# Row numbers subtracted on the way out of PSUM: an embedding tower whose one-hot columns are compared with a constant

## The chip, the cores and the metric

The kernel runs on one core of a Trainium2 chip. The time is that of the device for one execution, in microseconds; less is better. A core has five engines with a queue of instructions each: TensorE (PE in the rows, its weight loads PEld), VectorE (DVE), ScalarE (ACT), GpSimd (POOL) and SyncE (SP). They wait for each other by semaphores only.

## The reference

27 embedding tables of 1,000 to 125,000 rows of 128 numbers; a batch of 2048 samples with one id for each table. All pairs of a sample's 27 rows are multiplied out, the 351 products and 16 dense numbers go through three layers:

```python
e = jnp.stack([tbl_0[ids[:, 0]], ..., tbl_26[ids[:, 26]]], axis=1)      # 2048 x 27 x 128
dot = jnp.einsum('bnd,bmd->bnm', e, e)
z = dot.reshape(2048, 27 * 27)[:, idx]                                  # the 351 pairs i < j
h = jnp.concatenate([z, dense_ctx], axis=1)
h = jnp.maximum(h @ W_top1 + b_top1, 0.0)                               # 367 -> 512
h = jnp.maximum(h @ W_top2 + b_top2, 0.0)                               # 512 -> 256
y = h @ W_top3                                                          # 256 -> 1
```

## The kernel before

The batch is cut into 16 tiles of 128 samples; four tiles are a macro step, and half a macro step, 256 samples, is what the small layers and the one-hot work handle at a time.

A tile's embedding rows come in two ways. **Gathers:** GpSimd fetches the rows of 20 tables straight from memory, one indirect DMA for each table and tile, 320 in all, in a plain loop (line 438). Two buffers for tiles take turns (`emb`, with the ids in `ids_now`); a tile's gathers may start once VectorE has copied its ids (line 738, "the tile is opened"), which it does two tiles ahead. TensorE turns the gathered rows (line 485), ScalarE copies them into `emb_t`.

**One-hot units:** seven tables of 1000 rows are kept on the core, as two parts (`tab_hi`, `tab_lo`) with 125 partitions of 8 rows: table row 8p + k lies on partition p in column block k. A unit looks up 256 ids in one table. TensorE spreads the ids over all partitions into PSUM (line 454), ScalarE copies them to SBUF as fp16 (`idsb`, line 632), VectorE makes eight columns of ones, one for each k, by comparing the ids with partition p's row number 8p + k (`rowid`, line 759), and TensorE multiplies the two parts of the table by each column and adds up (lines 472 and 474). There are 56 units, so 448 such comparisons. A column of the next unit may overwrite that of the current one as soon as TensorE has used it; `idsb` has two buffers, and ids are spread two units ahead.

During the first seven units the tables are loaded: ScalarE casts a table to the high part (line 620), VectorE subtracts it for the low part (line 805), one of each ahead of a unit's copy of ids and columns.

Around this run the products of pairs (line 501, out by VectorE and ScalarE, lines 767 and 661), their turning and the layers of the half macro step before. The order of the steps is a list made once (`PRO` for the first units, then `FIRST`, `BODY`, `LAST`, `TAIL`), which TensorE, ScalarE and VectorE all follow; GpSimd runs by itself.

Of the kernel before, what the change touches and what calls it, by code (L numbers as in the profile page):

```python
# [5 lines left out]
def dlrm_tower(nc, dense_ctx, ids, tables, w_top1, b_top1, w_top2, b_top2, w_top3, out):  # L6
# [16 lines left out]
    fp32 = mybir.dt.float32  # L23
# [4 lines left out]
    ACT = mybir.ActivationFunctionType  # L28

    P = 128  # L30
# [23 lines left out]
    KT = 8  # L54
    RP = tables[ONEHOT[0]].shape[0] // KT
# [149 lines left out]
    with ctx:  # L205
        def sb(name, shape, dt):
            return ctx.enter_context(nc.sbuf_tensor(name, shape, dt))

        def sem(name):
            return ctx.enter_context(nc.semaphore(name))  # L210
# [2 lines left out]
        ids_now = sb("ids_now", [P, NS, NF], i32)  # L213
        ids16 = sb("ids16", [P, T, NO], fp16)
        idsb = sb("idsb", [P, 2, HALF], fp16)
        rowid = sb("rowid", [P, KT], fp32)
        ident = sb("ident", [P, P], fp32)
        ident16 = sb("ident16", [P, P], fp16)
        emb = sb("emb", [P, NS, NG, D], fp32)
# [3 lines left out]
        onehot = sb("onehot", [P, KT, HALF], f32r)  # L223
# [29 lines left out]
        ids_ps = ctx.enter_context(nc.psum_tensor("ids_ps", [P, HALF], fp32))  # L253
# [15 lines left out]
        rowid_done = sem("rowid_done")  # L269
# [7 lines left out]
        ids_out = sem("ids_out")  # L277
# [39 lines left out]
        def wait(engine, semaphore, count):  # L317

            if not isinstance(count, int) or count > 0:
                engine.wait_ge(semaphore, count)  # L320
# [100 lines left out]

        @block.gpsimd
        def _(pool):
            nc.gpsimd.iota(rowid[0:RP, :], [[1, KT]], base=0, channel_multiplier=KT,
                           allow_small_or_imprecise_dtypes=True).then_inc(rowid_done, 1)
            pool.wait_ge(ident_zero, 1)
            nc.gpsimd.affine_select(out=ident[:, :], in_=ident[:, :], compare_op=ALU.not_equal, fill=1.0, base=0,
                                    pattern=[[-1, P]], channel_multiplier=1).then_inc(ident_done, 1)

            with pool.Fori(1, NM * T // NS + 1) as opened:  # L430
                for slot in range(NS):

                    pool.wait_ge(ids_in, 16)

                    pool.wait_ge(tile_open[slot], opened)
                    for b, feats in enumerate(BATCHES):
                        for f in feats:
                            nc.gpsimd.indirect_dma_start(  # L438
                                out=emb[:, slot, SLOT[f], :], out_offset=None, in_=tables[f],
                                in_offset=bass.IndirectOffsetOnAxis(ap=ids_now[:, slot, f:f + 1], axis=0),  # L440
                            ).then_inc(gathered[slot][b], 16)
# [169 lines left out]
        def _(act):  # L611
# [11 lines left out]
            def copy_ids(ph, m, step):  # L623
                u = step[1]
                if ph is PRO and u < U + NO:
                    table_high(u - U)

                act.wait_ge(ids_full, U * m + u + 1)
                if ph is not PRO or u >= U + 2:

                    act.wait_ge(onehot_full, KT * (U * m + u - 1))
                nc.scalar.copy(idsb[:, u % 2, :], ids_ps[:, :]).then_inc(ids_out, 1)  # L632

            def onehot_out(ph, m, step):
                u = step[1]
# [65 lines left out]
            def run(ph, m):  # L701
                for step in ph.steps:
                    if step[0] == "ids":
                        copy_ids(ph, m, step)
                    elif step[0] == "onehot":
                        onehot_out(ph, m, step)
                    elif step[0] == "rows":
                        rows_out(ph, m, step)
                    elif step[0] == "dots":
                        dots_out(m, step)  # L710
                        if ph is FIRST and step[2] == NQ - 1 and step[1] < len(W_PARTS):
                            weights_high(step[1])
                    elif step[0] == "turn":
                        if ph is FIRST and step[1] == 1:

                            act.wait_ge(w_lo_done, len(W_PARTS))
                        if step[1] % 2 == 1:
                            turned_dots_out(act, nc.scalar.copy, ph, m, step)
                    else:
                        mlp_out(m - 1, step, main, 2 * (m - 1) + step[1])  # L720

            run(PRO, -1)

            act.wait_ge(weights_in, 16 * 2)
# [8 lines left out]
        def _(dve):  # L733
# [17 lines left out]
            def columns(ph, m, u):  # L751
                if ph is PRO and u < U + NO:
                    table_low(u - U)

                dve.wait_ge(ids_out, U * m + u + 1)
                for k in range(KT):

                    wait(dve, onehot_used, KT * (U * m + u - 1) + k + 1)
                    nc.vector.tensor_scalar(onehot[0:RP, k, :], idsb[0:RP, u % 2, :], rowid[0:RP, k:k + 1],  # L759
                                            None, ALU.is_equal).then_inc(onehot_full, 1)  # L760

            def dots_out(m, step):
# [70 lines left out]
            dve.wait_ge(ident_done, 1)  # L833
            nc.vector.tensor_copy(ident16[:, :], ident[:, :]).then_inc(ident16_done, 1)  # L834
            nc.vector.memset(emb_t[:, :, :, NF:ROW], 0.0).then_inc(pads_done, 1)
            dve.wait_ge(rowid_done, 1)
            run(PRO, -1)

            dve.wait_ge(lo_done, NO)
# [31 lines left out]
```

## Time and profile before

| | |
|---|---|
| time, median of 3 runs | 447.01 us (446.7 to 451.27) |
| span of the profiled execution | 445.1 us; its own whole time is not listed apart, the median is 1.9 us above its span |
| busy: TensorE, VectorE, ScalarE, GpSimd | 389.4, 273.7, 255.8, 305.1 us |
| granted TensorE clock, mean | 0.965 of full speed |

The rows further down are from that one execution. Times in them are microseconds from the start of the span, unless marked ns. In the timeline a row gives start, duration, engine, line, operation, the names it writes and reads, and in brackets the idle time in front of it and what ended that. Neighbouring instructions of one kind are merged, with their count behind an x. In the line views stand the shortest, the median and the longest duration in ns, then the first and the last start.

### The profile page before, as it was taken

The numbers are of one execution on the slowest core, as the hardware profiler recorded it, in microseconds if no ns is written. First come the engines' busy times: TensorE is split into PE (matmuls) and PEld (weight loads), VectorE is DVE, ScalarE is ACT, GpSimd is POOL, SyncE is SP. The second block draws the span as 40 slices with busy tenths as digits, with TensorE's granted clock in tenths as the row PEclk, the third lists the DMA queues.
The fourth block names the chain that finished last, engine by engine and source line by source line (L and its number), as shares of the span: only waits on it lengthen the run. The fifth ranks groups of instructions, "written<-read, shape, count | busy, mean of one in ns | idle before, by whom it ended". The sixth has DMA issues, their size and how long they took to land.

```text
span 445.1 us, 9298 instructions
## 1 busy us (share of the span) xinstructions
PE 389.4 (87%) x3016; PEld 357.6 (80%) x3016; DVE 273.7 (62%) x872; ACT 255.8 (57%) x587; POOL 305.1 (69%) x326
## 2 busy tenths in 40 slices
PE   2878889887969999899968899999999887698996
PEld 2767878786969888898968899798989886596885
DVE  6999667775847665773845856573777660150640
ACT  3446665756565665657553664756676654356543
POOL 5777777777777777777777777777777777773000
PEclk9999999999999999999986999999999999588999
DMA  7741223222212121222222222221122212221000
GB/s 202 199 121 53 55 69 85 70 55 55 54 51 53 55 55 53 58 55 54 52 52 55 53 54 53 56 54 52 49 54 55 55 53 55 56 54 31 2 1 0
DMA packets 16046, 26.67 MB, mean 60 GB/s; under 512 B 9135, under 2 KB 9647, under 8 KB 16010
## 3 DMA queue, kind: packets, MB, share of 16 engines
q0 software_dynamic: 10240, 20.99, 18.0%
q1 hardware_dynamic: 5226, 5.23, 4.4%
q8 instruction: 19, 0.31, 0.3%
q14 instruction: 17, 0.14, 0.1%
q10 hardware_dynamic: 544, 0.00, 0.1%
HBM read 26.19 MB, written 0.01 MB: 59 GB/s over the span
## 4 chain that ended last, share of the span: by engine, by line
POOL 61%; issue 22%; PE 13%; DMA 2%; DVE 1%; POOLq 0%; ACT 0%; DVEq 0%
POOL emb L438 61%; PE dot_ps L501 4%; DMA emb<-in_tbl_dram,ids_now 1%; PE turned L474 1%; PE turned L472 1%; PE turned L485 1%; PE turned L540 1%; PE turned L542 1%; PE turned L541 1%; DMA ids_sb<-in_ids_dram 1%; PE h_ps L540 0%; PE h_ps L576 0%; PE z_ps L541 0%; PE z_ps L540 0%; PE h_ps L541 0%
## 5 line engine op out<-in xcount | busy, mean ns | idle before, releaser
L438 POOL DMA_INDIRECT emb<-in_tbl_dram,ids_now x320 | 304.5, 952 | 99.9 <-issue 97.0
L759 DVE TENSOR_SCALAR onehot<-idsb,rowid 125x256 fp32r<-125x256 f16 x448 | 141.1, 384 | 40.6 <-PE turned L474 39.2
L501 PE MATMUL dot_ps<-emb_t 128*128 128x104 f32 x1024 | 132.5, 286 | 3.1 <-DVE dots L767 1.8
L501 PEld LDWEIGHTS dot_ps<-emb_t 128*128 128x128 f32 x1024 | 126.1, 200 | 8.7 <-DVE dots L767 1.9
L472 PE MATMUL turned<-onehot,tab_hi 125*128 125x256 f32 x448 | 121.4, 306 | 11.6 <-DVE onehot L759 9.1
L767 DVE COPY dots<-dot_ps 32x104 f32<-32x104 f32 x256 | 84.2, 329 | 51.1 <-PE dot_ps L501 48.6
L474 PE MATMUL turned<-onehot,tab_lo 125*128 125x256 f32 x448 | 114.8, 289 | 0.0
L661 ACT COPY dots<-dot_ps 32x104 f32<-32x104 f32 x256 | 85.0, 332 | 48.2 <-PE dot_ps L501 46.5
L472 PEld LDWEIGHTS turned<-onehot,tab_hi 125*128 125x128 f32 x448 | 88.4, 197 | 18.5 <-issue 10.8
L654 ACT COPY emb_t<-turned 128x512 f32<-128x512 f32 x80 | 80.2, 1082 | 19.3 <-PE turned L485 18.9
L474 PEld LDWEIGHTS turned<-onehot,tab_lo 125*128 125x128 f32 x448 | 88.8, 198 | 0.0
L639 ACT COPY emb_t<-turned 128x256 f32<-128x256 f32 x56 | 34.5, 616 | 76.2 <-PE turned L474 76.2
L485 PE MATMUL turned<-ident,emb 128*128 128x128 f32 x320 | 48.1, 281 | 24.5 <-DMA emb<-in_tbl_dram,ids_now 18.0
L485 PEld LDWEIGHTS turned<-ident,emb 128*128 128x128 f32 x320 | 35.2, 142 | 33.7 <-DMA emb<-in_tbl_dram,ids_now 15.5
L780 DVE TENSOR_TENSOR z_lo<-z_ps,z_hi 128x256 fp32r<-128x256 f32 (+1 forms) x21 | 8.3, 419 | 26.1 <-ACT z_hi L671 26.0
L632 ACT CAST idsb<-ids_ps 128x256 f16<-128x256 f32 x56 | 23.2, 415 | 0.0
L454 PE MATMUL ids_ps<-ident,ids 128*128 128x128 f16 x112 | 16.6, 231 | 6.9 <-DVE ident L834 3.9
L540 PE MATMUL h_ps<-z_hi,w_hi 128*128 128x256 f32 (+1 forms) x42 | 12.9, 308 | 3.2 <-DVE z_lo L780 3.2
L786 DVE SCALAR_TENSOR_TENSOR h_lo<-h_ps,h_hi 128x256 fp32r<-128x256 f32 x14 | 5.9, 425 | 15.3 <-ACT h_hi L677 15.3
L454 PEld LDWEIGHTS ids_ps<-ident,ids 128*128 128x128 f16 x112 | 6.6, 101 | 9.7 <-DVE ident L834 3.9
L517 PE MATMUL z_ps<-ident,dots 128*128 128x128 f32 x94 | 12.8, 275 | 0.8 <-DVE dots L767 0.8
L540 PE MATMUL z_ps<-z_hi,w_hi 128*128 128x256 f32 (+1 forms) x42 | 11.9, 284 | 0.0
(75 smaller groups left out, 333.5 us busy)
## 6 DMA issues: line engine op xcount, KB each, us to landing
emb<-in_tbl_dram,ids_now POOLq DMA_INDIRECT x320
dots<-in_tbl_dram SPq DMA_DIRECT2D x7, 448.0 KB
z<-in_W_top_dram SPq DMA_DIRECT2D x2, 512.0 KB
dots<-in_tbl_dram SPq DMA_DIRECT2D x7, 52.0 KB
z<-in_dense_ctx_dram SPq DMA_DIRECT2D x16, 8.0 KB
z<-in_W_top_dram SPq DMA_DIRECT2D x1, 222.0 KB
ids_sb<-in_ids_dram SPq DMA_DIRECT2D x1, 162.0 KB, 3.9
out_dram<-h SPq DMA_DIRECT2D x7, 1.0 KB
```

Of the source, the lines that this page charges most:

```text
L438: nc.gpsimd.indirect_dma_start(out=emb[:, slot, SLOT[f], :], out_offset=None, in_=tables[f], in_offset=bass.IndirectOffsetOnAxis(ap=ids_no ...
L454: last = nc.tensor.matmul(ids_ps[:, t * P:(t + 1) * P], ids16[:, 2 * half + t, n:n + 1].to_broadcast([P, P]), ident16[:, :], start=True, s ...
L472: nc.tensor.matmul(bank[:, 0:HALF], tab_hi[0:RP, n, k, :], onehot[0:RP, k, :], start=(k == 0), stop=False)
L474: nc.tensor.matmul(bank[:, 0:HALF], tab_lo[0:RP, n, k, :], onehot[0:RP, k, :], start=False, stop=(k == KT - 1)).then_inc(onehot_used, 1)
L485: last = nc.tensor.transpose(turned[ph.bank(step)][:, q * P:(q + 1) * P], emb[:, t % NS, SLOT[f], :], ident[:, :])
L501: last = nc.tensor.matmul(dot_ps[q % 2][:, g * S * NJ:(g + 1) * S * NJ].rearrange("p (s j) -> p s j", j=NJ), four.rearrange("d s f -> d (s ...
L540: nc.tensor.matmul(bank, w_hi, x_hi, start=first, stop=False)
L639: nc.scalar.copy(emb_t[:, 2 * half:2 * half + 2, :, ONEHOT[n]], turned[ph.bank(step)][:, 0:HALF].rearrange("d (t p) -> d t p", t=2)).then_ ...
L654: nc.scalar.copy(dst, src).then_inc(turned_out, 1)
L661: last = nc.scalar.copy(*own_dots(t, q, s))
L759: nc.vector.tensor_scalar(onehot[0:RP, k, :], idsb[0:RP, u % 2, :], rowid[0:RP, k:k + 1], None, ALU.is_equal).then_inc(onehot_full, 1)
L767: last = nc.vector.tensor_copy(*own_dots(t, q, s))
```

## The change

`rowid` becomes one number per partition, -8p. It is added as the spread ids leave PSUM: ScalarE's copy becomes an activation, Identity, with `rowid` as bias, so that `idsb` holds id - 8p. The comparison of column k then takes the constant k in place of an operand with one number per partition. The wait for `rowid` moves from VectorE to ScalarE. The multiplications stay as they are.

```diff
-        rowid = sb("rowid", [P, KT], fp32)
+        rowid = sb("rowid", [P, 1], fp32)
...
-            nc.gpsimd.iota(rowid[0:RP, :], [[1, KT]], base=0, channel_multiplier=KT,
+            nc.gpsimd.iota(rowid[:, :], [[0, 1]], base=0, channel_multiplier=-KT,
                            allow_small_or_imprecise_dtypes=True).then_inc(rowid_done, 1)
...
-                nc.scalar.copy(idsb[:, u % 2, :], ids_ps[:, :]).then_inc(ids_out, 1)
+                nc.scalar.activation(idsb[:, u % 2, :], ids_ps[:, :], ACT.Identity, bias=rowid[:, 0:1]).then_inc(ids_out, 1)
...
+            act.wait_ge(rowid_done, 1)
             run(PRO, -1)
...
-                    nc.vector.tensor_scalar(onehot[0:RP, k, :], idsb[0:RP, u % 2, :], rowid[0:RP, k:k + 1],
+                    nc.vector.tensor_scalar(onehot[0:RP, k, :], idsb[0:RP, u % 2, :], float(k),
                                             None, ALU.is_equal).then_inc(onehot_full, 1)
...
             nc.vector.memset(emb_t[:, :, :, NF:ROW], 0.0).then_inc(pads_done, 1)
-            dve.wait_ge(rowid_done, 1)
             run(PRO, -1)
```

What the added wait does to ScalarE's first instructions does not show in the diff. Before, with the semaphores that each waits for (`raw_in0` is the DMA of the first table, `ids_full` the spread ids):

```order
L614 DMA b<-in_b_top_dram 128x2x1
L620 ACT_TABLE_LOAD
L620 CAST tab_hi<-dots 125x1024 [waits raw_in0]
L632 CAST idsb<-ids_ps 128x256 [waits ids_full]
L620 CAST tab_hi<-dots 125x1024 [waits raw_in1]
```

And after, the same stretch of ScalarE:

```order
L614 DMA b<-in_b_top_dram 128x2x1
L620 ACT_TABLE_LOAD [waits raw_in0]
L620 CAST tab_hi<-dots 125x1024 [waits rowid_done]
L632 ACTIVATE idsb<-ids_ps,rowid 128x256 [waits ids_full]
L620 CAST tab_hi<-dots 125x1024 [waits raw_in1]
```

The wait for the first table's DMA now stands on the load of ScalarE's function table, ahead of the cast, and the cast waits for `rowid`. VectorE's first subtraction and columns, before (`hi_done` is the cast of the table, `onehot_used` a column that TensorE has used):

```order
L835 MEMSET emb_t 128x512x5
L805 TENSOR_TENSOR tab_lo<-dots,tab_hi 125x1024 [waits hi_done,rowid_done]
L759 TENSOR_SCALAR onehot<-idsb,rowid 125x256 [waits ids_out]
L759 TENSOR_SCALAR onehot<-idsb,rowid 125x256 x7
L805 TENSOR_TENSOR tab_lo<-dots,tab_hi 125x1024 [waits hi_done]
```

And after:

```order
L836 MEMSET emb_t 128x512x5
L806 TENSOR_TENSOR tab_lo<-dots,tab_hi 125x1024 [waits hi_done]
L760 TENSOR_SCALAR onehot<-idsb 125x256 [waits ids_out]
L760 TENSOR_SCALAR onehot<-idsb 125x256 x7
L806 TENSOR_TENSOR tab_lo<-dots,tab_hi 125x1024 [waits hi_done]
```

VectorE's instructions keep their places; a wait is gone, and the comparisons read one operand less.

## Rows read from the trace of the kernel before

**Rows 1.** The page: its head, and part 4, the chain by engine.
```profile
span 445.1 us, 9298 instructions
...
POOL 61%; issue 22%; PE 13%; DMA 2%; DVE 1%; POOLq 0%; ACT 0%; DVEq 0%
```

**Rows 2.** By line: page part 5, then line views (ns min/median/max, first to last start).
```profile
L438 POOL DMA_INDIRECT emb<-in_tbl_dram,ids_now x320 | 304.5, 952 | 99.9 <-issue 97.0
...
L438 POOL DMA_INDIRECT emb<-in_tbl_dram,ids_now x320: 943/947/1703, 4.1 to 404.9; - x160
...
L759 DVE TENSOR_SCALAR onehot<-idsb,rowid x448: 333/344/556, 8.3 to 360.4; 125x256 fp32r<-125x256 f16 x150
```

**Rows 3.** Timeline: start us, us; the third tile's ids opened, its first gather.
```profile
46.22 0.18 DVE L738 COPY ids_now<-ids_sb 128x27 int32<-128x27 int32 x1
...
54.50 1.70 POOL L438 DMA_INDIRECT emb<-in_tbl_dram,ids_now  x1 [0.30 <-issue]
```

**Rows 4.** Timeline: the last gather, and TensorE turning its rows.
```profile
404.95 0.94 POOL L438 DMA_INDIRECT emb<-in_tbl_dram,ids_now  x1 [0.30 <-issue]
...
407.53 0.66 PE L485 MATMUL turned<-ident,emb 128*128 128x128 f32 x4 [1.90 <-DMA emb<-in_tbl_dram,ids_now]
```

**Rows 5.** Timeline of VectorE's start: copies, casts, the first subtraction.
```profile
3.03 0.26 DVE L738 COPY ids_now<-ids_sb 128x27 int32<-128x27 int32 x2 [2.01 <-DMA ids_sb<-in_ids_dram]
3.21 0.52 DVE L746 CAST ids<-ids_sb 128x6 f16<-128x6 int32 x6
...
7.11 1.23 DVE L805 TENSOR_TENSOR tab_lo<-dots,tab_hi 125x1024 fp32r<-125x1024 f32 x1 [0.58 <-ACT tab_hi L620]
```

**Rows 6.** ScalarE: timeline of its start, then line views of Relu with and without bias.
```profile
1.75 1.28 ACT L620 ACT_TABLE_LOAD   x1 [1.75 <-issue]
5.96 1.04 ACT L620 CAST tab_hi<-dots 125x1024 fp32r<-125x1024 f32 x1 [2.93 <-DMA dots<-in_tbl_dram]
...
L684 ACT ACTIVATE h<-h_ps,b x7: 474/475/475, 171.0 to 437.0; 128x256 f32<-128x256 f32 x7
...
L677 ACT ACTIVATE h_hi<-h_ps x14: 384/384/436, 151.6 to 431.9; 128x256 fp32r<-128x256 f32 x14
```

**Rows 7.** Timeline: forty columns of ones, and one gather with the columns beside it.
```profile
30.65 12.65 DVE L759 TENSOR_SCALAR onehot<-idsb,rowid 125x256 fp32r<-125x256 f16 x40
...
33.23 0.95 POOL L438 DMA_INDIRECT emb<-in_tbl_dram,ids_now  x1 [0.30 <-issue]
...
33.48 0.34 DVE L759 TENSOR_SCALAR onehot<-idsb,rowid 125x256 fp32r<-125x256 f16 x1
33.74 0.55 DVE L759 TENSOR_SCALAR onehot<-idsb,rowid 125x256 fp32r<-125x256 f16 x1
34.21 0.34 DVE L759 TENSOR_SCALAR onehot<-idsb,rowid 125x256 fp32r<-125x256 f16 x1
```

**Rows 8.** Timeline: VectorE instructions that run across a gather's start, each with its gather.
```profile
11.89 0.40 DVE L759 TENSOR_SCALAR onehot<-idsb,rowid 125x256 fp32r<-125x256 f16 x1
11.96 0.95 POOL L438 DMA_INDIRECT emb<-in_tbl_dram,ids_now  x1 [0.30 <-issue]
...
29.46 1.27 DVE L805 TENSOR_TENSOR tab_lo<-dots,tab_hi 125x1024 fp32r<-125x1024 f32 x1
29.47 0.95 POOL L438 DMA_INDIRECT emb<-in_tbl_dram,ids_now  x1 [0.31 <-issue]
...
54.16 1.22 DVE L795 TENSOR_TENSOR w_lo<-z,w_hi 128x1024 fp32r<-128x1024 f32 x1 [1.11 <-ACT w_hi L699]
...
182.96 0.35 DVE L759 TENSOR_SCALAR onehot<-idsb,rowid 125x256 fp32r<-125x256 f16 x1 [0.36 <-PE turned L474]
183.07 1.05 POOL L438 DMA_INDIRECT emb<-in_tbl_dram,ids_now  x1 [0.30 <-issue]
```

**Rows 9.** Timeline: two successive products of a one-hot unit on TensorE.
```profile
12.84 0.28 PE L474 MATMUL turned<-onehot,tab_lo 125*128 125x256 f32 x1
12.96 0.28 PE L472 MATMUL turned<-onehot,tab_hi 125*128 125x256 f32 x1
```

## Prediction

> **What bounds the kernel now.** I read the page first: its chain of work that ended last gives 61% of the span to GpSimd's gathers and 22% to "issue", the short pause in front of each of them [rows 1]. So next come the gathers themselves [rows 2]: 320 of them, median 0.947 us, with 97.0 us of pauses between them, 0.304 each, and so one gather every 1.251 us without a break, from 4.1 to 405.9 us. 320 x 1.251 is 400.4 us of the 401.8 that they take. Nothing holds them up from above: the third tile's ids are opened by 46.40 us and its first gather starts only at 54.50, 8.1 us later [rows 3]. Behind them the kernel needs 39.2 us: TensorE stands idle 1.9 us for the last gather's rows, turns them at 407.53 and runs the last products to 445.1 [rows 1, 4]. The last column of ones is written at 360.4 us [rows 2], so what the change makes cheaper has no part in those 39 us. What counts is whether gathers get longer or shorter: each nanosecond there arrives at the end.
>
> **The parts that cost nothing.** GpSimd's iota gets smaller; the first gather waits for ids that VectorE copies by 3.29 us, not for it [rows 5]. The wait for the row numbers leaves VectorE and goes to ScalarE; the iota is the first thing that GpSimd does, and waits for nobody. But there it sits in front of the first table's cast, and the order of instructions shows what that moves: the wait for the first table's DMA now stands on ScalarE's load of its function table. Before, this load ran at 1.75 us for 1.28 us while that DMA was under way, and the cast began at 5.96 [rows 6]; now the load begins there and the cast 1.28 us later. Behind it queue the first copy of ids, VectorE's first subtraction and columns, and TensorE's first unit. The cover is the 8.1 us before the third tile's first gather; cost 0, and 1.3 us if the cover were gone.
>
> The copy of ids becomes an activation with a per-partition bias. Relu with such a bias takes 0.475 us, Relu without 0.384, both 256 wide from PSUM [rows 6]: 0.09 more, for 448 / 8 = 56 copies 5.1 us of ScalarE. It is two units ahead of its reader, and ScalarE is idle two fifths of the time; the 1.9 us that TensorE waits for the last gather would take up a late rest. Cost 0; less than 0 it can't be.
>
> **The columns.** 448 comparisons lose their operand of one number per partition. Back to back they start 0.26 us apart (33.48 to 33.74 [rows 7]). What would they need without it? Short copies and casts of 27 and 6 elements start 0.09 and 0.07 apart (two copies end 0.26 after the first's start, six casts 0.52, one alone takes about 0.17 [rows 5]), so the fixed part is 0.07. A subtraction of 1024 elements is followed by the next instruction after 1.19 us (29.46 to 30.65 [rows 7, 8]), of which 0.04 is a hold, its record being 1.27 and not 1.23 [rows 5]; less 0.07 that is 1.08, or 1.05 ns an element. 256 elements at that rate would alone be 0.27, more than the measured spacing: the comparison handles two elements in that time, 0.133, and with 0.07 it comes to 0.205. The remaining 0.057 I give to fetching the operand. Bounds: 0.205 if all of it goes, 0.262 if none does. I take 0.205, since copies, casts and subtraction agree on the fixed part. That saves VectorE 448 x 0.057 = 25 us, none of it on the path.
>
> By the Trainium skill (Vector Engine (DVE) Microarchitecture Reference, section 5.2) a built-in operation pays about 75 ns beside its elements; that would make the spacing 0.208 and the sum less than 0.5 us larger; the casts' 0.07 agrees with it.
>
> **What the columns do to the gathers.** Two things in the rows. First, a gather is lengthened by a VectorE instruction that runs across its start, by the time that this instruction's end lies more than 0.13 us after the gather's start: the subtraction of 54.16 ends 0.88 after the start of the gather at 54.50, which takes 1.70 in place of 0.947, 0.75 more [rows 3, 8]; the comparison of 182.96 ends 0.24 after its gather's start and costs 0.10 [rows 8]. A comparison that starts only 0.07 before the gather loses the race: at 11.89 it is itself stretched to 0.40, and the gather is not [rows 8]. As a comparison lasts 0.35, it does harm when it starts between 0.22 and some 0.085 before a gather, a window of 0.133, as wide as its elements take. Second, in its second half a gather holds a comparison back: the one of 33.74 takes 0.55, and the next starts at 34.21, 0.27 before the following gather [rows 7].
>
> Now the steps by 0.26. After such a hold the comparisons start 0.27 and 0.01 before the gather, one on each side of the window. That is why a stream of forty columns runs beside ten gathers with none over 0.95, and why all excess over the median, (952 - 947) ns x 320 = 1.6 us [rows 2], is half that one subtraction: columns cost at most 0.85 us now. **Steps of 0.205 break this.** The record shrinks to 0.29, the window to 0.162 to 0.03 before the gather; the starts are 0.27 and 0.065 before it, and 0.065 is inside. The gather is lengthened by 0.287 - 0.065 - 0.13 = 0.09 us, and since the hold moves with the gather, so is each following one in the stream.
>
> How many? A unit of eight columns takes 8 x 0.205 and one hold of 0.21, 1.85 us, and so covers 1.48 gather starts. The first finds it at any phase: 0.133 / 0.205 x half of 0.133 = 0.043. The rest, 0.48, costs 0.09 each: 0.086 for a unit, 56 x 0.086 = 4.8 us. Then the six subtractions between units in the first 30 us. Today a unit with its subtraction lasts three gathers (from 11.89 to 30.65 are five such units, 3.75 each), so each starts like that of 29.46, 0.01 before a gather, which goes unharmed [rows 8]. After the change four columns follow the held one (starting 0.27 before the gather) and the subtraction starts at -0.27 + 4 x 0.205 = 0.55, ends 1.23 later at 1.78; the next gather, itself moved by 0.09, starts at 1.34, and is lengthened by 1.78 - 1.34 - 0.13 = 0.31. Six times, 1.9 us (bounds: 0 as now, 1.07 each).
>
> Sum: 4.8 + 1.9 - 0.85 of today's = 5.9, say **6 us slower**. The profiled span is 445.1, 1.9 under the median of 447.01; I put the difference on the median: **453 us**. Low end of this case: TensorE, which frees a column every 0.236 us (two products 0.118 apart [rows 9]), sets the spacing everywhere; then only chance phases hurt, 0.133 / 0.236 x 0.067 x 56 x 1.48 = 3.1, with no subtraction + 2.2: 449.2. I don't take it, as after a hold VectorE is 0.2 us behind and catches up at its own pace. High end: every one of the 83 starts pays the full 0.133 and each subtraction 1.07: 11.0 + 6.4 - 0.85 = 16.6, 463.6.
>
> A mechanism that would go much further: VectorE keeps the gather out for whole instructions and from one to the next. Then each start in a unit waits for the unit's end, on average 0.8 us: 83 x 0.8 = 66, 513 us. Forty columns beside gathers of 0.95 speak against it [rows 7]. The Trainium skill (SBUF — State Buffer, Who interferes with whom) states that a VectorE instruction which uses two ports, and a GpSimd one, lock each other out for the whole instruction. That there is such a lock the rows bear out; that it lasts the whole instruction they don't, as 0.35 long records every 0.26 us would then leave no gap.
>
> **Rivals.** *Nothing happens*: the 0.057 is not the operand's fetch but the comparison's own, spacing and phases stay: 447.0, or 446.2 if the columns' 0.85 vanish. For it: no row shows a comparison with a constant. Against: the fixed part of three other operations. *Columns get cheaper, gathers hardly suffer*: the steps fall outside the window, above 0.225 or under 0.16 us, or TensorE's pace rules: 449.2. *Faster by over 1%*, 4.5 us, has no source in the rows: all excess of the gathers is 1.6 us (445.4 if it all went), and the 39 us behind them hold no comparison. *Whole-instruction lock*: above.
>
> **Chances.** Forecast 0.56, nothing 0.26, cheaper but harmless 0.13, lock 0.01; 0.04 for a gain that I don't see. Over 1% (4.5 us, about what a measurement tells here) slower: 0.50 of the forecast and the lock, 0.51; within: nothing, harmless, and 0.06 at the forecast's low end, 0.45; faster 0.04. The range runs from 446, under "nothing", to 460, which leaves out the upper quarter of the forecast's bounds.
>
> **What would show it.** Comparisons 0.20 to 0.21 apart and 0.29 long; ScalarE's copy of ids 0.09 longer; the first cast at 7.2; a gather mean near 0.97 instead of 0.952 with the median still 0.947, and many between 1.0 and 1.08; subtractions with gathers of 1.2 beside them; the last gather some 6 us later, the 39 us behind it unchanged. I am wrong if the spacing stays at 0.26, or if it falls and the gathers stay at 0.952.

## The result, and the profile after

The changed kernel takes 456.17 us (median of 3 runs, 454.16 to 457.19) against 447.01 before; ratio 1.0171, 95% interval 1.0109 to 1.0232 (the ratio is formed from all the runs; the two medians alone would give 1.0205). In time the interval is 4.9 to 10.4 us, so the forecast of 6 lies within it, and what sets the measured loss apart from the forecast is read from the trace. The profiled execution has a span of 455.3 us, 10.2 more than that of before.

The page and the line views answer to [rows 1, 2] (the line views give shortest, median and longest in ns, then first and last start):

```profile
span 455.3 us, 9298 instructions
...
POOL 55%; issue 20%; PE 17%; DVE 3%; DMA 3%; ACT 2%; POOLq 0%; SPq 0%; DVEq 0%; ACTq 0%
...
L438 POOL DMA_INDIRECT emb<-in_tbl_dram,ids_now x320 | 313.5, 980 | 99.9 <-issue 96.6
L760 DVE TENSOR_SCALAR onehot<-idsb 125x256 fp32r<-125x256 f16 x448 | 108.3, 305 | 58.1 <-PE turned L474 55.6
```
```profile
L438 POOL DMA_INDIRECT emb<-in_tbl_dram,ids_now x320: 940/947/3916, 4.1 to 413.9; - x160
...
L760 DVE TENSOR_SCALAR onehot<-idsb x448: 273/282/547, 9.9 to 369.0; 125x256 fp32r<-125x256 f16 x150
...
L632 ACT ACTIVATE idsb<-ids_ps,rowid x56: 457/469/486, 8.6 to 356.7; 128x256 f16<-128x256 f32 x56
```

The gathers are still the chain, the pauses between them are what they were, and their median is the same 947 ns. Their sum is 9.0 us larger (313.5 - 304.5), with one that lasts 3.9 us. The comparisons are shorter, and VectorE is busy for 241.2 us instead of 273.7. So VectorE works less and the kernel is slower. One gather in the middle of a stream of columns, with the columns beside it, each in a row of its own (start and duration in us), answers to [rows 7]:

```profile
53.94 0.28 DVE L760 TENSOR_SCALAR onehot<-idsb 125x256 fp32r<-125x256 f16 x1
54.01 1.03 POOL L438 DMA_INDIRECT emb<-in_tbl_dram,ids_now  x1 [0.31 <-issue]
54.15 0.28 DVE L760 TENSOR_SCALAR onehot<-idsb 125x256 fp32r<-125x256 f16 x1
...
54.75 0.41 DVE L760 TENSOR_SCALAR onehot<-idsb 125x256 fp32r<-125x256 f16 x1
55.08 0.28 DVE L760 TENSOR_SCALAR onehot<-idsb 125x256 fp32r<-125x256 f16 x1
55.27 0.28 DVE L760 TENSOR_SCALAR onehot<-idsb 125x256 fp32r<-125x256 f16 x1
55.35 1.02 POOL L438 DMA_INDIRECT emb<-in_tbl_dram,ids_now  x1 [0.30 <-issue]
```

The columns step by 0.20. The gather holds one (0.41), the next two start 0.27 and 0.08 before the following gather, and the one at 0.08 lengthens it; so it goes on along the stream: 65 of the 78 gathers that begin within a column's record are lengthened by more than 0.01, against 11 of 120 before. The subtractions of the tables, each between two units, answer to the rows at 29.46 in [rows 8]:

```profile
24.57 1.21 DVE L806 TENSOR_TENSOR tab_lo<-dots,tab_hi 125x1024 fp32r<-125x1024 f32 x1
25.37 1.23 POOL L438 DMA_INDIRECT emb<-in_tbl_dram,ids_now  x1 [0.30 <-issue]
...
26.91 1.02 POOL L438 DMA_INDIRECT emb<-in_tbl_dram,ids_now  x1 [0.30 <-issue]
27.44 1.21 DVE L806 TENSOR_TENSOR tab_lo<-dots,tab_hi 125x1024 fp32r<-125x1024 f32 x1
28.23 1.24 POOL L438 DMA_INDIRECT emb<-in_tbl_dram,ids_now  x1 [0.30 <-issue]
```

Both run across the start of a gather and cost it 0.29. And this is the long one, which no row of before resembles:

```profile
71.41 0.69 DVE L796 TENSOR_TENSOR w_lo<-z,w_hi 112x512 fp32r<-112x512 f32 x1 [0.68 <-ACT w_hi L699]
71.76 3.92 POOL L438 DMA_INDIRECT emb<-in_tbl_dram,ids_now  x1 [0.30 <-issue]
72.02 0.31 DVE L747 CAST ids<-ids_sb 128x6 f16<-128x6 int32 x3
72.24 3.31 DVE L760 TENSOR_SCALAR onehot<-idsb 125x256 fp32r<-125x256 f16 x16
75.98 0.94 POOL L438 DMA_INDIRECT emb<-in_tbl_dram,ids_now  x1 [0.30 <-issue]
```

It begins within a subtraction of the weights, sixteen columns follow without a gap, none of them is held (3.31 / 16 is 0.207 each), and the gather ends 0.13 after the last of them.

Taking every gather's record less 0.946, and putting what is left down to the VectorE instruction that ends 0.13 after the time by which the gather is late, the difference comes apart like this (us, with the number of gathers):

| lengthened by | before | after |
|---|---|---|
| columns of ones | 0.65 (11) | 5.32 (65) |
| subtractions of the tables | 0.18 (1) | 2.51 (7) |
| subtractions of the weights | 0.76 | 0.06 |
| sixteen columns, one gather shut out | 0 | 2.97 (1) |
| first gather of all | 0.15 | 0.15 |

The rest (0.0 and -0.2) are records around and just under 0.946. The sums over all 320 are 1.77 and 10.78, the 9.0 of the page. The last gather ends 9.0 later, at 414.87, and the end follows 40.4 us after it instead of 39.2. Two rows of a view by stretches, before and after, from the last gather's end to the end of the span (stretch, its length, busy time of PE, PEld, DVE, ACT and POOL with counts, granted clock, DMA share, GB/s):

```profile
405.89:445.10 39.21, 32.42 (x238) 28.59 (x238) 12.97 (x44) 16.92 (x51) 0.00 (x0) 0.96 0.01 3
```
```profile
414.87:455.30 40.43, 33.67 (x238) 29.18 (x238) 12.97 (x44) 16.67 (x50) 0.00 (x0) 0.92 0.01 3
```

The same 238 products, at a mean granted clock of 0.92 instead of 0.96: the lower of the two levels, 1.2 GHz, lasted longer. In sum 9.0 us of gathers and 1.2 of tail.

### The profile page after: what moved, and what is told of

Same layout as the page of the kernel before. It is cut to its first block, busy times and chain, and to the rows that moved or that the text cites. A ratio compares the mean times of both kernels' runs of the same rounds, so it can differ in the third digit from the quotient of the medians.

```text
span 455.3 us, 9298 instructions
## 1 busy us (share of the span) xinstructions
PE 391.1 (86%) x3016; PEld 361.1 (79%) x3016; DVE 241.2 (53%) x872; ACT 259.7 (57%) x587; POOL 314.1 (69%) x326
## 4 chain that ended last, share of the span: by engine, by line
POOL 55%; issue 20%; PE 17%; DVE 3%; DMA 3%; ACT 2%; POOLq 0%; SPq 0%; DVEq 0%; ACTq 0%
POOL emb L438 55%; PE dot_ps L501 4%; PE turned L472 3%; PE turned L474 2%; DMA dots<-in_tbl_dram 1%; DVE onehot L760 1%; DMA emb<-in_tbl_dram,ids_now 1%; PE turned L485 1%; DVE tab_lo L806 1%; PE turned L540 1%; PE h_ps L576 1%; PE turned L542 1%; PE turned L541 1%; DVE dots L768 0%; PE h_ps L540 0%
## 5 line engine op out<-in xcount | busy, mean ns | idle before, releaser
L438 POOL DMA_INDIRECT emb<-in_tbl_dram,ids_now x320 | 313.5, 980 | 99.9 <-issue 96.6
L760 DVE TENSOR_SCALAR onehot<-idsb 125x256 fp32r<-125x256 f16 x448 | 108.3, 305 | 58.1 <-PE turned L474 55.6
L501 PEld LDWEIGHTS dot_ps<-emb_t 128*128 128x128 f32 x1024 | 127.5, 202 | 9.0 <-DVE dots L768 2.1
L472 PEld LDWEIGHTS turned<-onehot,tab_hi 125*128 125x128 f32 x448 | 90.5, 202 | 13.0 <-issue 5.8
L474 PEld LDWEIGHTS turned<-onehot,tab_lo 125*128 125x128 f32 x448 | 90.7, 202 | 0.0
L485 PE MATMUL turned<-ident,emb 128*128 128x128 f32 x320 | 50.5, 289 | 36.0 <-DMA emb<-in_tbl_dram,ids_now 31.0
L485 PEld LDWEIGHTS turned<-ident,emb 128*128 128x128 f32 x320 | 36.3, 146 | 45.8 <-DMA emb<-in_tbl_dram,ids_now 25.9
L632 ACT ACTIVATE idsb<-ids_ps,rowid 128x256 f16<-128x256 f32 x56 | 26.2, 469 | 0.0
L365 DVE COPY z<-z_ps 128x4 f32<-128x4 f32 (+13 forms) x50 | 7.1, 202 | 9.3 <-PE z_ps L517 9.2
```

Of the source, the lines that this page charges most:

```text
L438: nc.gpsimd.indirect_dma_start(out=emb[:, slot, SLOT[f], :], out_offset=None, in_=tables[f], in_offset=bass.IndirectOffsetOnAxis(ap=ids_no ...
L472: nc.tensor.matmul(bank[:, 0:HALF], tab_hi[0:RP, n, k, :], onehot[0:RP, k, :], start=(k == 0), stop=False)
L474: nc.tensor.matmul(bank[:, 0:HALF], tab_lo[0:RP, n, k, :], onehot[0:RP, k, :], start=False, stop=(k == KT - 1)).then_inc(onehot_used, 1)
L485: last = nc.tensor.transpose(turned[ph.bank(step)][:, q * P:(q + 1) * P], emb[:, t % NS, SLOT[f], :], ident[:, :])
L501: last = nc.tensor.matmul(dot_ps[q % 2][:, g * S * NJ:(g + 1) * S * NJ].rearrange("p (s j) -> p s j", j=NJ), four.rearrange("d s f -> d (s ...
L632: nc.scalar.activation(idsb[:, u % 2, :], ids_ps[:, :], ACT.Identity, bias=rowid[:, 0:1]).then_inc(ids_out, 1)
```

## The experiments

The theory: the comparison with a constant steps by 0.20, and so falls across the gathers' starts; each harmful start costs a gather about 0.08, each subtraction about 0.3, and nothing else in the change costs anything. Rivals: ScalarE's activation or the later table load does it; or any denser stream of VectorE's writes does. Of the long gather the theory says nothing; it is taken up after experiment 5.

**1. ScalarE's part alone.** The comparison keeps an operand of one number per partition (it now holds k, the same on every partition, in a constant `kcol` made at the start):

```diff
...
-                    nc.vector.tensor_scalar(onehot[0:RP, k, :], idsb[0:RP, u % 2, :], float(k),
+                    nc.vector.tensor_scalar(onehot[0:RP, k, :], idsb[0:RP, u % 2, :], kcol[0:RP, k:k + 1],
...
```

> Only ScalarE's part of the change: the row number is subtracted as the ids leave PSUM, and the late load of the function table is in too; the columns are still compared with an operand of one number per partition, now k on every partition. Theory (the steps of the comparisons do it): steps 0.26 us, records 0.34, gathers 0.952 on average with hardly one over 1.0, 447 us within 2. Rival (the activation with a bias, or the first cast 1.3 us later, costs the time): steps 0.26 and yet 450 to 456.

Measured: 447.5 us, ratio 1.0016 [0.999, 1.0042]. The comparisons step by 0.262 as before, and the gathers take what they took before:

```profile
L441 POOL DMA_INDIRECT emb<-in_tbl_dram,ids_now x320 | 304.8, 953 | 99.8 <-issue 96.6 <-DVE ids_now L742 3.2
```

The activation and the later load are in it, and no cost of theirs shows.

**2. The constant alone.** In the kernel before, only the comparison's operand is replaced; ScalarE's copy stays plain, so the subtraction of the row numbers is left out:

```diff
-                    nc.vector.tensor_scalar(onehot[0:RP, k, :], idsb[0:RP, u % 2, :], rowid[0:RP, k:k + 1],
+                    nc.vector.tensor_scalar(onehot[0:RP, k, :], idsb[0:RP, u % 2, :], float(k),
```

> Only VectorE's part: columns are compared with the constant k, and ScalarE copies the ids as before, so the subtraction of the row number is left out. Theory: steps 0.20, gathers beside columns 1.02 to 1.03, mean 0.975 to 0.985, 453 to 457 us, as with the whole change. Rival (ScalarE's part costs the time): steps 0.20 and 447.

Measured: 455.08 us, ratio 1.0196 [1.017, 1.0222]: a loss as large as that of the whole change, within the intervals.

```profile
L438 POOL DMA_INDIRECT emb<-in_tbl_dram,ids_now x320 | 312.3, 976 | 99.9 <-issue 97.2 <-DVE ids_now L738 2.7
...
L759 DVE TENSOR_SCALAR onehot<-idsb x448: 273/283/544, 8.3 to 367.7; 125x256 fp32r<-125x256 f16 x150
```

Its gathers are lengthened by columns 4.65 (58 gathers), by subtractions of the tables 1.90, and one is shut out again, 3.69 us long, beside the same sixteen columns.

**3. The wait for the row numbers behind the first cast.** The table load is early again:

```diff
+                if ph is PRO and u == U:
+                    act.wait_ge(rowid_done, 1)
...
-            act.wait_ge(rowid_done, 1)
```

> The whole change with ScalarE's wait for the row number ahead of the first copy of ids, so that the function table is loaded early again. Theory: the first cast is back near 6 us and nothing else follows, since the tiles are opened far ahead: 452 to 457 us, gathers as with the whole change. Rival (the late load counts in full): 1.3 to 1.6 us less than the whole change by the start of the first product alone, and no subtraction that costs a gather. It also shows whether a gather of nearly 4 us comes again: if the stretch of sixteen columns that shut one out is a matter of phase, it will be gone or elsewhere.

Measured: 453.76 us, ratio 1.0176 [1.0145, 1.0207], the same as the whole change within the intervals. The load stands at 1.75 and the cast at 5.96, as in [rows 6]; columns 4.51 (57), table subtractions 1.72, the shut-out gather 3.81 us. So no price of the late load shows, here or in experiment 1, which has it in.

**4. The spacing given back.** After each comparison VectorE copies one number from one place of an unused buffer to another (the main line):

```diff
...
+                    nc.vector.tensor_copy(pace[:, at:at + 1], pace[:, 0:1]).then_inc(pace_done, 1)
...
```

> The whole change and behind every comparison a copy of one element, which does nothing but take VectorE's time. Theory (the phase of the steps against the gather decides, not the constant): steps 0.26 to 0.27, comparisons start 0.21 before and 0.05 after a gather, outside the window of 0.16 to 0.03, gathers beside columns 0.95 again, 447 to 449 us, with 448 instructions more. Rival (comparisons with a constant shut gathers out by themselves, or every further VectorE instruction does): 454 us and more.

Measured: 449.92 us, ratio 1.0079 [1.0047, 1.0112]. VectorE has 448 instructions more than in the whole change, and yet the loss is smaller: 1.0079 against 1.0171, and 6 us between the medians.

```profile
L440 POOL DMA_INDIRECT emb<-in_tbl_dram,ids_now x320 | 307.0, 959 | 99.8 <-issue 96.9 <-DVE ids_now L741 2.9
...
L762 DVE TENSOR_SCALAR onehot<-idsb x448: 272/279/522, 9.5 to 362.9; 125x256 fp32r<-125x256 f16 x150
...
30.00 1.21 DVE L811 TENSOR_TENSOR tab_lo<-dots,tab_hi 125x1024 fp32r<-125x1024 f32 x1
...
30.21 1.82 POOL L440 DMA_INDIRECT emb<-in_tbl_dram,ids_now  x1 [0.30 <-issue]
```

The comparison itself is as short as with the constant, 0.28, but the median step, back to back, is 0.263 again: columns cost the gathers 0.55 us (9 gathers), as before the change. The 2.5 us by which its gathers exceed those of before (4.30 in place of 1.77, in the profiled executions) are phase: three of the table subtractions now begin 0.21 ahead of a gather and cost it 0.87 each, 2.90 in all with a fourth, and those of the weights 1.10. So the harm is not in the constant as such, nor in the short record, but in the step. On the long gather this run says nothing, since no gather began in the place where the others were shut out.

**5. The ids read from PSUM.** TensorE adds the row number, and VectorE compares straight from PSUM (the two main places; ScalarE's copy goes, and the ids are spread one unit ahead):

```diff
...
+                    last = nc.tensor.matmul(ids_ps[:, at:at + P], rowid[:, :], ones16[:, :],
+                                            start=False, stop=True)
...
-                    nc.vector.tensor_scalar(onehot[0:RP, k, :], idsb[0:RP, u % 2, :], float(k),
+                    nc.vector.tensor_scalar(onehot[0:RP, k, :], ids_ps[0:RP, :], float(k),
...
```

> The columns are compared with the constant straight from PSUM, where TensorE has already added the row number (a product with one row more per 128 ids); ScalarE's copy and its SBUF buffer are gone, the ids are spread one unit ahead. Reading PSUM, a comparison should take about 0.41 us: VectorE's copies of 8 and 104 elements from PSUM take 0.155 and 0.255, 1.04 ns an element, and 0.155 + 248 x 0.00104 = 0.41. Theory (a gather is kept out only while VectorE runs an instruction that reads and writes the on-core memory beside GpSimd through both of its ports; one operand in PSUM, and there is no such lock): the gathers beside columns stay at 0.947, their excess falls from 5.3 us to under 0.3, what is left is that of the subtractions of the tables (2 to 3) and of the weights (0 to 1), no gather of 3.9 us; VectorE has 448 x 0.1 = 45 us more, beside the gathers; 446 to 449 us. Rival (any unbroken run of VectorE's writes lengthens a gather that starts beside it, and longer ones more): 0.41 - 0.07 - 0.13 = 0.2 for every gather beside columns, more than 10 us, 455 to 460 us.

Measured: 463.97 us, ratio 1.038 [1.0324, 1.0436]. The time missed, the mechanism did not:

```profile
L437 POOL DMA_INDIRECT emb<-in_tbl_dram,ids_now x320 | 303.9, 950 | 111.8 <-issue 94.5 <-DVE ids_now L738 17.3
L759 DVE TENSOR_SCALAR onehot<-ids_ps x448: 404/412/426, 8.1 to 389.8; 125x256 fp32r<-125x256 f32 x150
...
53.52 2.74 DVE L759 TENSOR_SCALAR onehot<-ids_ps 125x256 fp32r<-125x256 f32 x8 [1.31 <-PE turned L478]
53.73 0.94 POOL L437 DMA_INDIRECT emb<-in_tbl_dram,ids_now  x1 [0.31 <-issue]
```

A comparison takes 0.41, and 124 gathers begin within one, but columns lengthen the gathers by 0.007 us in all; no column is held either (404 to 426 ns). What the gathers still lose comes from the subtractions, which read and write the on-core memory. The Trainium skill (SBUF — State Buffer, Who interferes with whom) says that a VectorE instruction with at most one input in that memory, outside the two-port modes, does not contend with GpSimd; this trace agrees. The run changed the comparison's pace together with its source (0.33 a step, 0.41 a record), so it excludes that just any dense stream of VectorE's writes delays the gathers; that it is the ports which free them is the explanation of the Trainium skill, and was not tested apart. The time went into a new bound: GpSimd waits 17.3 us for tiles to be opened, since the units, with a product more per 128 ids, a step of 0.33 and a single buffer for the ids, have become slower than the gathers; TensorE has 76% of the chain. Which of the three weighs most was not separated.

**The shut-out gather.** The table's 2.97 us were in none of the theories. In which circumstances does it happen? From here on each kernel ran once, and the argument goes by its trace and not by its time. The kernel before, run beside them, had a median of 446.39 us (444.95 to 450.74) for experiments 6 and 7, and single runs of 449.18 for 8 to 10, 449.74 for 11 and 450.48 for 12.

**6. The casts ahead of the sixteen columns put behind them.**

```diff
-                elif step == ("dots", 1, NQ - 1):
-                    steps += [step, ("ids16", 1)]
+                    if self is not PRO and step == ("onehot", U0 + U // T + 1):
+                        steps.append(("ids16", 1))
```

> The whole change, and the three short casts of the second half's ids come after the columns of the next two units instead of ahead of them. One gather of 3.9 us began beside the subtraction of the weights, with these casts and then 16 columns behind it. Theory A (the casts between the subtraction and the columns put the gather's second part on the wrong side of the first column, and without them it gets in like the others): no gather over 1.7 us, the columns' gathers as before (60 of about +0.08), span 450 to 452. Theory B (a gather that a subtraction has delayed is shut out by whatever unbroken stream of comparisons follows): a gather of 3.5 to 4 us again beside these 16 columns, span 453 to 456.

Measured: 454.53 us, one run, span 452.7. Theory B, and longer than it said:

```profile
71.06 0.69 DVE L796 TENSOR_TENSOR w_lo<-z,w_hi 112x512 fp32r<-112x512 f32 x1 [0.68 <-ACT w_hi L699]
71.36 4.46 POOL L438 DMA_INDIRECT emb<-in_tbl_dram,ids_now  x1 [0.30 <-issue]
71.67 3.32 DVE L760 TENSOR_SCALAR onehot<-idsb 125x256 fp32r<-125x256 f16 x16
```

The casts have no part in it, except that without them the gather doesn't get through even its first part: it ends 0.83 after the columns, as long as after a subtraction that held up its start (0.82 in the rows at 28.23 above), not 0.13.

**7. A pause after each unit's eight columns**, in which VectorE writes 256 zeros a partition into an unused buffer:

```diff
...
+                wait(dve, pause_done, U * m + u)
+                nc.vector.memset(pause[:, :], 0.0).then_inc(pause_done, 1)
```

> The whole change, and after each unit's eight columns VectorE fills 256 numbers of an unused buffer with zeros, about 0.3 us (128 numbers take 0.165). Theory (the shut-out gather waits for the stream of comparisons to end, and anything that reads nothing lets it in): the gather beside the 16 columns ends after the first eight, about 2.2 us long in place of 3.9; the others beside columns still about +0.08 each, some 60 of them; span 452 to 454. Rival (the gather was late by itself or by memory, not by the columns): 3.9 us again, or gone without relation to the columns' end.

Measured: 453.81 us, one run, span 451.9.

```profile
72.30 2.31 POOL L440 DMA_INDIRECT emb<-in_tbl_dram,ids_now  x1 [0.30 <-issue]
...
72.80 1.70 DVE L762 TENSOR_SCALAR onehot<-idsb 125x256 fp32r<-125x256 f16 x8
74.50 0.27 DVE L765 MEMSET pause<- 128x256 f32 x1
```

2.31 where 2.2 was expected: the gather gets in as soon as the stream is broken. It is the columns that shut it out. The other columns cost 4.60 (58 gathers), as with the whole change.

**8. Two subtractions of the weights exchanged**, in the whole change (their loads are exchanged with them):

```diff
-                   (ZC[2][1], z_flat[:, 0:H1], w1_hi[:, 2, :], w1_lo[:, 2, :]),
-                   (P, z_flat[:, 0:H1C * H2], w2_hi[:, :, :], w2_lo[:, :, :])]
+                   (P, z_flat[:, 0:H1C * H2], w2_hi[:, :, :], w2_lo[:, :, :]),
+                   (ZC[2][1], z_flat[:, 0:H1], w1_hi[:, 2, :], w1_lo[:, 2, :])]
...
```

> The whole change, with two of the three weight subtractions exchanged: that of 128 x 1024 numbers now stands ahead of the sixteen columns of the third tile, where that of 112 x 512 stood, and that one a tile later. Theory A (it is this place in the program: sixteen columns there wait for nobody, run without a break, and keep out whichever part of a gather is not through before the first of them): a gather begins within the subtraction of 1.2 us with near certainty, and it lasts until these columns end: 3.6 to 5 us. Theory B (it is the subtraction of 112 partitions, the only one after which it was seen): that gather lasts at most 1.9 us, as beside the other 128 x 1024 subtractions, and a gather of over 2.5 us can appear a tile later, if one begins there within the 0.69 us of the other.

Measured: 450.41 us, one run, span 448.5. No gather over 1.44 us. But it told less than hoped: the gather began 0.09 before the end of the large subtraction and was not delayed by it. Theory B's second half is not borne out either: a gather began 0.32 into the smaller subtraction, now at 98.79, lasted 1.19 and was let in; but there a wait of 0.07 and a MEMSET of 0.06 stand between subtraction and columns.

**9. The same exchange in the kernel before** (the same diff):

> The kernel before (columns compared with one number per partition, 0.262 apart) with the same exchange of the two weight subtractions. If the unbroken run shuts a gather out whatever its step: 4 to 6 us for the gather that begins within the 128 x 1024 subtraction, here too, and the kernel before has only been spared because no gather began in that place. If the longer step leaves a gap in which the gather gets in: at most 1.9 us. I lean to the second, 0.7, since none of the gathers beside columns in the kernel before lasted over 1.1 us.

Measured: 447.24 us, one run, span 445.4.

```profile
75.22 1.23 DVE L795 TENSOR_TENSOR w_lo<-z,w_hi 128x1024 fp32r<-128x1024 f32 x1 [1.11 <-ACT w_hi L699]
75.71 1.56 POOL L438 DMA_INDIRECT emb<-in_tbl_dram,ids_now  x1 [0.30 <-issue]
```

0.74 - 0.13 more than 0.946, the subtraction's share alone. At steps of 0.262 it gets in. Since experiment 12 came out alike at 0.20, this does not show that the step matters. Nor does any other run: in the four kernels whose columns step by 0.26 (before and experiments 1, 4 and 9) no gather began within the subtraction of 512 numbers a partition.

**10. Casts and subtraction behind the sixteen columns:**

```diff
-                elif step == ("dots", 1, NQ - 1):
-                    steps += [step, ("ids16", 1)]
+                    if self is not PRO and step == ("onehot", U0 + U // T + 1):
+                        steps.append(("ids16", 1))
...
-                        if ph is FIRST and step[2] == NQ - 1 and step[1] < len(W_PARTS):
+                        if ph is FIRST and step[2] == NQ - 1 and step[1] in (0, 2):
                             weights_low(step[1])
                     elif step[0] == "ids16":
+                        if ph is FIRST and step[1] == 1:
+                            weights_low(1)
```

> The whole change, with the casts and the 112 x 512 subtraction behind the sixteen columns, so that ahead of these stand only copies out of PSUM. If the columns of this place keep gathers out by themselves: whichever gather overlaps their start lasts until they end, up to 4 us. If it takes a subtraction ahead of them: the gathers beside them last 0.95 to 1.05 us, every one, as beside the other columns, and one column in each is held (about 0.41).

Measured: 451.3 us, one run, span 449.4. No gather beside those columns is over 1.03, and columns are held to 0.39 and 0.41. (The sixteen came as twice eight, 0.33 apart, since the second ids were late; in experiment 7 eight were enough to see a gather kept out.) With no subtraction ahead the columns of this place let the gathers in.

**11. The subtraction over 128 rows instead of 112:**

```diff
-                   (ZC[2][1], z_flat[:, 0:H1], w1_hi[:, 2, :], w1_lo[:, 2, :]),
+                   (P, z_flat[:, 0:H1], w1_hi[:, 2, :], w1_lo[:, 2, :]),
```

> The whole change, with the third tile's subtraction of the weights over 128 x 512 numbers in place of 112 x 512 (16 rows more, of numbers that nobody uses); nothing else moves, so the gather should again begin some 0.1 to 0.5 us into it. Theory A (any subtraction, then sixteen unbroken columns of this place, shuts the gather out): 3.5 to 4.5 us for that gather, span 451 to 456. Theory B (it takes an instruction on fewer partitions than GpSimd's): that gather lasts at most 1.3 us (0.95, or lengthened by the subtraction's end less 0.13), a column beside it is held to 0.41, span 448 to 451.

Measured: 454.32 us, one run, span 452.5. Not the partitions:

```profile
70.88 0.69 DVE L796 TENSOR_TENSOR w_lo<-z,w_hi 128x512 fp32r<-128x512 f32 x1 [0.68 <-ACT w_hi L699]
71.20 3.94 POOL L438 DMA_INDIRECT emb<-in_tbl_dram,ids_now  x1 [0.30 <-issue]
...
71.71 3.32 DVE L760 TENSOR_SCALAR onehot<-idsb 125x256 fp32r<-125x256 f16 x16
```

**12. Experiments 3 and 8 together**, which brings a gather well into the large subtraction there (the diffs are those two):

> The two weight subtractions exchanged as before, and the wait for the row numbers placed behind the first table's cast, as in the variant that kept the early load of the function table; that only moves the gathers' phase, so that one should begin well inside the 128 x 1024 subtraction of the third tile and be delayed by it (with the exchange alone it began 0.09 us before the subtraction's end and was not). Theory A (a gather that loses its start to a subtraction there stays shut out while sixteen columns follow without a break): 4 to 5 us for it. Theory B (it is the subtraction of 512 numbers a partition that does it): at most 1.9 us, and a column beside it held to 0.41.

Measured: 451.26 us, one run, span 449.4.

```profile
71.03 1.22 DVE L797 TENSOR_TENSOR w_lo<-z,w_hi 128x1024 fp32r<-128x1024 f32 x1 [1.11 <-ACT w_hi L701]
71.17 1.90 POOL L438 DMA_INDIRECT emb<-in_tbl_dram,ids_now  x1 [0.30 <-issue]
...
72.39 3.65 DVE L761 TENSOR_SCALAR onehot<-idsb 125x256 fp32r<-125x256 f16 x16
```

Theory B: 1.9 us, of which the subtraction accounts for 0.95 (it ends 1.085 after the gather's start, less 0.13), and a column is held. So all six kernels, in which a gather began within the subtraction of 512 numbers a partition with casts or columns following at once, shut it out until the columns ended or were interrupted (the whole change and experiments 2, 3, 6, 7 and 11); after subtractions of 1024 numbers none did, in the same place or in others. The gather need not be delayed by the subtraction first: in experiment 2 it began only 0.12 before the subtraction's end. What sets the two subtractions apart inside VectorE, these runs don't tell; that stays open. All six kernels have the step of 0.20, and whether the gather would be shut out at 0.26 too was not seen. So the 3.0 us may come with the phase that the change happens to give, and not with the shorter comparison as such.

Without the shut-out gather (experiments 8, 10, 12) the last gather ends at 410.4 to 411.5, still 4.5 to 5.6 us later than the 405.89 of before. The profiled spans, 448.5 to 449.4, are only 0.8 to 2.1 above those of the kernel before that ran beside them (447.3, 447.3 and 448.6), one execution each, so the whole times alone don't show this rest. No version is shown to beat the kernel before, and by shorter gathers none can by much: these hold 1.77 us of excess in all.

## Why the prediction came out as it did

**Step and record.** Forecast 0.205 and 0.287; the median step is 0.202 and the record 0.28. So fetching the operand cost the 0.06 that was left over after elements and fixed part. The rival "nothing happens" fell with it, and so did TensorE's pace of 0.236, the forecast's low end.

**What the columns do.** Forecast: starts at 0.27 and 0.065 ahead of a gather, 0.09 each, 4.8 in all. Measured: 0.27 and 0.07 to 0.08, 5.32 / 65 = 0.082 each, 5.3 in all; 4.4 to 4.9 in the other kernels with this step. The rival of cheaper but harmless columns fell by that. Experiment 4 shows that the step is the cause, and experiment 5 that it isn't dense writing as such. The rule that a gather is lengthened by the record's end less 0.13 held for subtractions too.

**The subtractions.** Forecast six at 0.31, 1.9; measured seven, four at 0.29 and three of the first four at 0.56, 0.18 and 0.62, 2.5 in all. With other phases it was 1.7 to 2.2 (experiments 2, 3, 6, 8, 10 to 12), and 3.2 with the pauses of experiment 7.

**What before had.** The forecast took 0.85 off for the columns, which measured 0.65. In all about 1.5 of 1.6 went, since the weights' subtraction at 51.67 no longer costs a gather anything (0.06 for 0.76). That was luck of phase.

**ScalarE and the start.** The activation costs 0.054 more than the copy (0.469 for 0.415), not 0.09, and is hidden as said (experiment 1). The first cast came at 7.66 where 7.2 was forecast, because the DMA that the load waits for landed later:

```profile
6.37 1.28 ACT L620 ACT_TABLE_LOAD   x1 [6.37 <-DMA dots<-in_tbl_dram]
7.66 1.04 ACT L620 CAST tab_hi<-dots 125x1024 fp32r<-125x1024 f32 x1
...
43.74 0.18 DVE L739 COPY ids_now<-ids_sb 128x27 int32<-128x27 int32 x1
...
57.93 0.94 POOL L438 DMA_INDIRECT emb<-in_tbl_dram,ids_now  x1 [0.31 <-issue]
```

The cover was there: the third tile was opened at 43.9, 14 us ahead of its first gather. Experiments 1 and 3 show no price.

**The step that failed: "in its second half a gather holds a comparison back".** In one place of 320 no comparison was held, and the gather waited 2.97 us for sixteen of them. That is the rival of the lock that goes from one instruction to the next; it was given 1 in 100 for all streams, and was seen in one. The Trainium skill (SBUF — State Buffer, Who interferes with whom) has GpSimd wait for the whole of an instruction that uses both ports; in the columns' other streams the trace shows waits of at most 0.12 us and gathers that get in between two instructions, and here a wait across sixteen. No term of the sum held it: the forecast moved the tables' subtractions against the gathers and left the three of the weights as they were, though the change moves these too. The size could not have been read from before, where no gather began within the subtraction concerned.

**The 39 us behind the gathers** were to stay and grew by 1.2. The same 238 products after the last gather, from the view by stretches of experiments 3 and 2 (both with the step of 0.20):

```profile
412.67:450.50 37.83, 30.93 (x238) 27.31 (x238) 12.96 (x44) 16.59 (x50) 0.00 (x0) 1.00 0.01 3
```
```profile
413.59:452.90 39.31, 32.43 (x238) 27.95 (x238) 12.98 (x44) 16.64 (x50) 0.00 (x0) 0.96 0.01 3
```

37.8 us at the full clock, 39.3 at 0.96, and 40.4 at 0.92 in the profiled run after the change. Two stretches of 2 us, of after and of experiment 3:

```profile
416.00:418.00 2.00, 1.48 (x6) 0.85 (x7) 0.00 (x0) 0.33 (x1) 0.00 (x0) 0.50 0.00 0
```
```profile
416.00:418.00 2.00, 1.93 (x16) 1.86 (x16) 0.65 (x2) 1.19 (x4) 0.00 (x0) 1.00 0.01 1
```

In both TensorE had just been idle for 2.79 us, waiting for the last gather's rows. After that it ran at 1.2 GHz to about 422 in the one, and at 2.4 GHz throughout in the other. So the 1.2 us are the granted clock's, which differed between executions; in the other kernels with these 238 products the stretch took 37.8 to 39.3 us, whatever their step. The columns are done by then (369.0 is the start of the last).

**The sum.** Forecast 5.9. Of the measured 10.2 the forecast's own terms make 6.0 (5.32 + 2.51 - 1.53, less 0.3 of records around 0.946), the shut-out gather 3.0 and the clock 1.2. That 6.0 comes so near to 5.9 is in part luck: columns and tables' subtractions cost 1.1 more than forecast, and the weights' subtraction, which the forecast left alone, gave 0.7 back. Between the medians, 447.01 and 456.17, it is 9.2 us, 3.2 more than forecast; the profiled execution was the longest of the three.

## What to carry to other kernels

When the gathers of GpSimd are the chain, an instruction of VectorE was priced here by when it ends after a gather's start, not by its length: cheaper instructions in a stream can be the dearer ones. Look for what the stream's step does against the gather's rhythm after each held instruction, before and after. Reading the ids from PSUM took the comparisons out of GpSimd's way (0.007 us on 124 gathers); whether that pays depends on the engines that fill PSUM, and here it did not (463.97 us).

## What had not been expected of the hardware

- One number per partition as an operand costs a comparison of 256 numbers 0.06 us of step (0.262 to 0.202), nearly half of what its elements take (0.133); the record shrinks by as much. By the Trainium skill (Vector Engine (DVE) Microarchitecture Reference, section 5.2) the rest beside the elements would be 75 ns; the trace has 0.202 - 0.133 = 0.069.
- An unbroken stream of such comparisons can keep a gather out for its whole length: 3.3 us of columns gave 2.7 to 3.5 us of delay in five kernels (and 1.4 in the sixth, where the stream was broken), each time after the weights' subtraction of 512 numbers a partition. Why after that one, and whether it needs the step of 0.20, stays open.
- 124 gathers began within a comparison that reads PSUM, and none was lengthened by it by over 0.01 us.
- Writing 256 zeros between two units let the waiting gather in at once (2.31 us instead of 3.92).
